# A tiny TensorE product behind each group's last-row products and behind its mask products

## The diff under test

A function `push` is added: a product of a 128x1 column of zeros with a 128x1 column of ones, whose single result goes into a corner of a bank that is not in use at that point. It is called twice in each group of all 24 rounds: behind the four last-row products, and behind the four mask products. Nobody waits for it.

```diff
+        def push():
+
+            nc.tensor.matmul(PS[0:1, PB, 0, 0:1], zcol[:, 0:1], ones[:, 0:1], start=True, stop=True)
+
         def l1_pe(pe, l, k):
...
                     nc.tensor.matmul(PS[0:1, CAR, j, :], lring[:, GR * h + j:GR * h + j + 1], G[:, s, 0:D],
                                      start=True, stop=True).then_inc(l_row, 1)
+                push()
                 for j in range(GR):
...
                     ins = nc.tensor.matmul(PS[:, SUM + h, j, :], M[:, GR * h + j, :], G[:, s, 0:D],
                                            start=True, stop=True)
                 ins.then_inc(l_sum, 1)
+                push()
                 if last:
                     pe.wait_ge(l_sq, gl)
                     node_sums(pe, tile - GR, 1 - h)
```

## The program it belongs to

```python
def prop(z):
    return segment_sum(edge_weight[:, None] * z[src], dst, num_segments=N)
for i in range(5):
    z = h @ W[i] + b[i]
    x_start = prop(z)
    xi = h
    for _ in range(5):
        xi = (prop(xi) + x_start) / (2.0 + 0.9)
    mean, var = jnp.mean(xi, axis=0), jnp.var(xi, axis=0)
    out = gamma[i] * (xi - mean) / jnp.sqrt(var + 1e-5) + beta[i]
    h = jnp.where(out > 0, out, 0.01 * out)
```

## Where the time went without the edit

| what | value |
|---|---|
| time, median of 3 runs | 13078.82 us (13077.04 to 13111.63) |
| profiled execution: its own time / its span | 13105.4 us / 13103.6 us |
| TensorE products busy | 7329.0 us, 56% of the span, 38141 instructions |
| weight loads busy | 5689.9 us, 43% |
| VectorE busy | 6569.3 us, 50% |
| GpSimd busy | 6951.8 us, 53% |
| mean granted TensorE clock | 0.679 of full speed |

### One profiled run, no edit

How to read it: one execution, slowest core, us unless ns; L and a number is a source line. 1 busy time by engine, 2 the same in 40 slices (tenths; PEclk the granted TensorE clock), 3 DMA queues, 4 the chain that set the end, 5 groups by cost and what they waited for, 6 DMA issues and landing times. The chain is left out here.

```text
span 13103.6 us, 166522 instructions
## 1 busy us (share of the span) xinstructions
PE 7329.0 (56%) x38141; PEld 5689.9 (43%) x38141; DVE 6569.3 (50%) x22409; ACT 1226.6 (9%) x2646; POOL 6951.8 (53%) x7094
## 2 busy tenths in 40 slices
PE   3533756676655775555765556766557255561071
PEld 2323634564433663334653335644336244561050
DVE  5543255455555455555455554555554655451066
ACT  0022000000000010000010000100000410241004
POOL 4656256534666426665436565255554455666654
PEclk8755566677666786666786667876667567785555
DMA  3133344314444224443134442244441411462106
GB/s 113 38 119 125 70 83 85 60 35 88 84 83 84 41 59 85 82 84 72 31 80 84 83 83 52 47 87 83 83 81 31 147 58 50 120 180 57 24 22 240
DMA packets 1026346, 1051.83 MB, mean 80 GB/s; under 512 B 190046, under 2 KB 885423, under 8 KB 1026089
## 3 DMA queue, kind: packets, MB, share of 16 engines
q0 software_dynamic: 204800, 382.27, 19.9%
q1 hardware_dynamic: 698344, 512.94, 12.2%
q10 hardware_dynamic: 123072, 155.41, 3.7%
HBM read 552.56 MB, written 509.93 MB: 81 GB/s over the span
## 5 line engine op out<-in xcount | busy, mean ns | idle before, releaser
L901 POOL DMA_INDIRECT G<-tab,gidx x4800 | 4570.8, 952 | 4266.5 <-issue 2309.8
L1074 PE MATMUL PS<-G,M 128*128 128x128 f32 x9600 | 2551.3, 410 | 2228.2 <-DVE G L392 1882.4
L1074 PEld LDWEIGHTS PS<-G,M 128*128 128x128 f32 x9600 | 2087.5, 279 | 2761.0 <-DVE G L392 2082.0
L1059 PE MATMUL PS<-G,lring 128*1 128x128 f32 x9600 | 1849.3, 355 | 306.3 <-DMA G<-tab,gidx 232.4
L394 DVE SCALAR_TENSOR_TENSOR G<-G,whole,PS 1x128 f32<-1x128 f32 (+1 forms) x3900 | 1303.6, 334 | 914.0 <-remote 225.2
L1026 DVE TENSOR_TENSOR Y<-PS,big 128x512 f32<-128x512 f32 x950 | 657.2, 692 | 1989.0 <-remote 1707.1
L415 DVE TENSOR_SCALAR M<-keyrow,keycol,wccol 128x128 f32 (+1 forms) x4804 | 1349.8, 362 | 25.7 <-issue 1.9
L1059 PEld LDWEIGHTS PS<-G,lring 128*1 128x1 f32 x9600 | 875.4, 101 | 1002.9 <-DMA G<-tab,gidx 285.4
L1070 PE MATMUL PS<-M,G 128*128 128x128 f32 x2000 | 600.7, 397 | 544.2 <-DVE G L392 541.0
L1035 ACT COPY big<-PS 128x512 f32 x250 | 146.5, 586 | 8055.8 <-remote 5728.6
L1070 PEld LDWEIGHTS PS<-M,G 128*128 128x128 f32 x2000 | 463.3, 285 | 629.1 <-DVE G L392 592.4
(11 more groups left out here) (412 smaller groups left out, 10255.5 us busy)
## 6 DMA issues: line engine op xcount, KB each, us to landing
tab<-Y SPq DMA_DIRECT2D x1200, 256.0 KB
G<-tab,gidx POOLq DMA_INDIRECT x4800
big<-agg SPq DMA_DIRECT2D x90, 832.0 KB, 6.6
x<-big ACTq DMA_DIRECT2D x60, 832.0 KB, 3.8
big<-x SPq DMA_DIRECT2D x60, 832.0 KB, 4.8
xt_d<-big ACTq DMA_DIRECT2D x30, 858.0 KB, 7.4
x2n<-big ACTq DMA_DIRECT2D x30, 838.5 KB
big<-x2n SPq DMA_DIRECT2D x30, 838.5 KB
```

The costliest lines, as they stand in the source:

```text
L901: pool.indirect_dma_start(G[:, t % RG, 0:D], None, tab_in(k), bass.IndirectOffsetOnAxis(ap=gidx[:, t:t + 1], axis=0)).then_inc(l_got[t % R ...
L1059: nc.tensor.matmul(PS[0:1, CAR, j, :], lring[:, GR * h + j:GR * h + j + 1], G[:, s, 0:D], start=True, stop=True).then_inc(l_row, 1)
L1074: ins = nc.tensor.matmul(PS[:, SUM + h, j, :], M[:, GR * h + j, :], G[:, s, 0:D], start=True, stop=True)
```

## Measured

The kernel now needs 1.7% more time.

| kernel | median | runs | ratio to before, 95% interval |
|---|---|---|---|
| before | 13090.32 us | 8 | 1 |
| with the change | 13311.35 us (13283.47 to 13356.25) | 8 | 1.0168 (1.0151 to 1.0186) |

What follows compares the result with a forecast made beforehand. No engine was taken as full; a recurring wait for late mask-product reports sets the pace and stays. 13,079 us plus about 40 us of exposed tiny products, rounded down, gave 13,110 us, range 12,750 to 13,220.

Steps and rivals of the forecast that it cites:

- the waits stay: 24 rounds: VectorE and GpSimd still wait for mask products reported about 3 us late; VectorE's additions lose 1707 us.
- The rival in which a product behind cures the late reports: Ordinary groups: GpSimd's 2.37 us gap shrinks to 0.3 in 475 pairs, saving 980 us; faster by over 0.3%: chance 0.3.
- join these pauses: TensorE: lateness looks like a pause of its output, about 3 us, which a tiny product joins without shortening the waits.
- exposed time of the tiny products: 250 groups of the last rounds: some 0.15 us per group not hidden, about 40 us.
- the sums over nodes run without idle time before them: 250 groups of the last rounds: taken to mean TensorE is close to setting the pace, exposing some 0.15 us each.

## Afterwards

### Why the prediction was wrong

The forecast was 13,110 us in a range of 12,750 to 13,220; the kernel took 13,311 us, slower than its upper end.

- That the waits stay, and that a product behind does not bring a late report out, was right: with a tiny product directly behind the last-row products VectorE still waited. Its remote waits (those that the profile could put down to no instruction) ahead of the ordinary rounds' additions and of the running sums (without the first copy of each group) came to 1932 us together before and 1866 after; those ahead of the last rounds' copies rose from 505 to 664. The rival in which a product behind cures the late reports was priced with 475 pauses of GpSimd; there are 437, and none of its gain came.
- **The step that failed is that the tiny products would only join these pauses and leave them as they are.** They changed which report is held and for how long. VectorE's remote wait ahead of the running sums rose from 225 to 953 us: a late report was now often that of the last-row products, by which VectorE's running sums and then the mask products are started. In the second (odd) group of each pair that a batch of eight gathers feeds, the running sums started over 2 us late in 98 of 418 cases, in place of 1. GpSimd's stalls of 3 to 6 us behind a batch went from 20 to 69 of 437 in the ordinary rounds (those that are not the last of a layer); in these 69 the odd group's mask products ended only after the gathers had run dry (2.56 us behind the end of the last gather's issue, by the median), and GpSimd waited for them. The ordinary rounds were forecast at no loss and lost 101 us.
- The last rounds were forecast to lose some 40 us, as exposed time of the tiny products. They lost 121 us, and for another reason. That the sums over nodes run without idle time before them means only that they follow the mask products directly: in one of these rounds TensorE's products were busy for 322 of 427 us. The stretch from the report of a pair's first (even) group to that of the odd one did not grow (7.14 us by the median before, 6.44 after). What came later is the even group's report itself: its median stood 1.13 us ahead of the end of the last gather's issue before and 1.65 us behind it after, and GpSimd's stalls in these rounds grew by 104 us.
- The price of one tiny product was forecast at 0.2 us and measured 0.19 us by the timeline (two products of the trace), but it matters little: made 128 columns wide they were busy for 1153 us in place of 491, and the kernel took 13,323 us, the same within the noise.
- That the two places can be priced one by one failed too. The product behind the last-row products alone cost 67 us (13,155 against 13,088), the one behind the mask products alone 82 us, both 221. Alone, each left the late starts of the running sums over 2 us rare (2 and 26 of 418) and the long stalls at 19 and 21; with both they are 98 and 69. The granted clock does not make that difference: it was 0.658 with the product behind the mask products alone and 0.656 with both.

The main cause of the 221 us is thus reports that come later, not the added work: GpSimd's stalls behind its batches of gathers grew by 215 us in the profiled executions, out of 222 by which these rounds grew. In 50 of the 69 longer stalls the last report of the odd group's last-row products came 5.6 us behind their end, by the median, and 0.24 us behind the end of the last gather's issue. That late reports hang on the gathers was tested: where GpSimd also let its gathers land every four tiles, the addition's remote wait went from 1707 to 63 us, and the tiny products cost 109 us instead of 221. Why TensorE's reports are held at all stays open, and so does what costs the 109 us that are left there; the products' own time may be a part of those.

### What to carry to other kernels

If an engine is idle and yet its consumer waits, look at the semaphore events behind the record's end: here the record of a product ended 3 us before its report came. Extra instructions on such an engine are then priced less by their own time than by which report they delay past which deadline: here two small losses (67 and 82 us) made a far larger one together (221 us). Before tuning the engine itself, find out what the release of the late reports coincides with, by letting that traffic pause once more: in this kernel that left the time as it was (ratio 0.9995) and told more than taking work away from TensorE did.

### What the runs showed that I had not expected

- Where three or more late reports of TensorE are released jointly, they come 42 to 43 ns apart. In each of the six kernels in which GpSimd pauses only behind eight or more gathers every joint release fell into such a pause, and the median one came 1.64 to 1.78 us behind the end of the last gather's issue. Single late reports come out while gathers are still being issued as well: 141 before and 586 with the change.
- Less work on TensorE made the kernel 9% slower: with half of the mask products of the ordinary rounds left out it took 14,264 us, since GpSimd went into its next batch at once in half of its pauses, and the last-row reports then came late through that whole batch: 205 of 437 stalls were over 6 us.
- One more wait of GpSimd in each batch of eight gathers, 3.10 us long on average in the ordinary rounds, left the time where it was (ratio 0.9995): the stall behind the batch fell from 2.48 to 0.43 us, and the last rounds gained 212 us, about what the ordinary rounds lost.
